# Splitting two weight blocks on ScalarE and VectorE, a third far block of statistics on ScalarE, and a shorter bound at the turn

**Trace summary.** How to read it: one execution, slowest core, us unless ns; L and a number is a source line. 1 busy time by engine, 2 the same in 40 slices (tenths; PEclk the granted TensorE clock), 3 DMA queues, 4 the chain that set the end, 5 groups by cost and what they waited for, 6 DMA issues and landing times.

```text
span 363.5 us, 27691 instructions; the slowest of 8 cores (360.6 to 363.5 us)
## 1 busy us (share of the span) xinstructions
PE 325.3 (89%) x12197; PEld 319.1 (88%) x12197; DVE 316.8 (87%) x1449; ACT 210.1 (58%) x643; POOL 130.9 (36%) x336
## 2 busy tenths in 40 slices
PE   0024599999999999999999999999999999999996
PEld 0013379999999999999999999999999999999995
DVE  1768888998999989999898899999999999989996
ACT  2049915565656656566565665656656566566662
POOL 2029635334343343433434423232232322323220
PEclk9999999999999999999999999999999999999999
DMA  6999900000000000000000001001101001110011
GB/s 188 330 341 330 310 5 5 2 1 0 1 1 0 1 1 0 1 1 0 1 0 0 3 32 33 32 22 33 33 32 33 22 32 34 33 33 22 32 34 34
DMA packets 10109, 18.64 MB, mean 51 GB/s; under 512 B 1248, under 2 KB 7776, under 8 KB 9696
## 3 DMA queue, kind: packets, MB, share of 16 engines
q1 hardware_dynamic: 9936, 18.35, 15.4%
q10 hardware_dynamic: 144, 0.00, 0.0%
HBM read 13.64 MB, written 4.72 MB: 50 GB/s over the span
## 4 chain that ended last, share of the span: by engine, by line
PE 47%; DVE 30%; DMA 8%; POOL 5%; issue 5%; SPq 3%; ACT 0%; DVEq 0%; POOLq 0%
PE bank L824 34%; PE bank_last L824 11%; DMA far<-x_far 8%; DVE total L710 8%; DVE rows L717 8%; DVE parts L678 8%; DVE centred L736 4%; POOL added L454 3%; PE bank L799 2%; DVE parts L698 2%; SPq L321 1%; SPq L315 1%; POOL scales L371 1%; SPq L318 1%; DVE powers L703 0%
## 5 line engine op out<-in xcount | busy, mean ns | idle before, releaser
L824 PE MATMUL bank<-parts,w_lo 128*128 128x48 f16 x4512 | 237.3, 183 | 1.0 <-issue 0.6
L824 PE MATMUL bank<-parts,w_hi 128*128 128x48 f16 x4512 | 237.0, 183 | 0.0
L824 PEld LDWEIGHTS bank<-parts,w_lo 128*128 128x128 f16 x4512 | 192.9, 96 | 1.2 <-issue 0.7
L824 PEld LDWEIGHTS bank<-parts,w_hi 128*128 128x128 f16 x4512 | 192.5, 96 | 0.0
L824 PE MATMUL bank_last<-parts,w_lo 128*128 128x48 f16 x1504 | 86.3, 183 | 0.0
L710 DVE TENSOR_REDUCE total<-bank 128x48 f32<-128x96 f32 x282 | 71.0, 252 | 16.1 <-PE bank L824 16.0
L824 PE MATMUL bank_last<-parts,w_hi 128*128 128x48 f16 x1504 | 81.0, 183 | 0.0
L824 PEld LDWEIGHTS bank_last<-parts,w_hi 128*128 128x128 f16 x1504 | 64.4, 96 | 0.0
L824 PEld LDWEIGHTS bank_last<-parts,w_lo 128*128 128x128 f16 x1504 | 64.3, 96 | 0.0
L517 ACT ACTIVATE bank_last<-seeds,scales 128x96 f32<-128x96 f32 x94 | 32.3, 343 | 42.4 <-DVE total L710 42.4
L510 ACT ACTIVATE bank<-seeds,scales 128x288 f32<-128x288 f32 x94 | 46.4, 493 | 10.1 <-POOL scales L371 10.1
(11 more groups left out here) (136 smaller groups left out, 352.3 us busy)
## 6 DMA issues: line engine op xcount, KB each, us to landing
x<-x_own SPq DMA_DIRECT2D x3, 1536.0 KB, 21.3
out<-x SPq DMA_DIRECT2D x48, 96.0 KB, 1.7
w_raw<-w_t SPq DMA_DIRECT2D x8, 512.0 KB, 10.4
far<-x_far SPq DMA_DIRECT2D x7, 576.0 KB, 29.4
far<-x_far SPq DMA_DIRECT2D x3, 192.0 KB, 18.8
bias_sb<-bias ACTq DMA_DIRECT2D x1, 4.0 KB, 5.7
```

Of the source, the lines that this page charges most:

```text
L824: return pe.matmul(acc(t, o), weights(w, o, k), moving(t, k), start=False, stop=(w is w_hi and k == K - 1 and o == BOUNDS[group_of(o) + 1] ...
```

**Starting point.**

| what | value |
| --- | --- |
| median of 3 runs | 364.26 us (363.69 to 365.51) |
| the profiled execution: its own time | 365.4 us |
| its span on the slowest core (core 1) | 363.5 us |
| spans of all cores | 360.6 to 363.5 us |
| TensorE matmuls busy | 325.3 us, 89% |
| VectorE busy | 316.8 us, 87% |
| ScalarE busy | 210.1 us, 58% |
| GpSimd busy | 130.9 us, 36% |
| granted TensorE clock | 1.000 on all cores |

**Task.**

```python
Wm = W[:, :, (kh - 1) // 2, 0]                      # 1024 x 1024
def step(carry, x):
    new = relu(einsum('oc,ncw->now', Wm, carry) + bb) + x
    return (new, new)
xs = moveaxis(gn(x), 2, 0)
_, ys = scan(step, xs[0], xs[1:])                   # down, 47 steps
down = concatenate([xs[:1], ys], axis=0)
_, ys2 = scan(step, down[-1], down[:-1], reverse=True)   # up, 47 steps
return x + moveaxis(concatenate([ys2, down[-1:]]), 0, 2)
```

**Change tried.**

- Weight blocks 1 and 3: ScalarE makes the high part straight from the raw block, in one pass with the scale, and VectorE makes the low part (raw times scale minus high) behind its first and second load of the own half. GpSimd makes the other six low parts.
- ScalarE takes the far blocks 1, 3 and 5 in place of 3 and 4. The two roots of the weight norms come behind its second far block, ahead of the third.
- VectorE takes the weight maxima and the line's maximum at far block 4 (before, at 5 and 6), the moments of ScalarE's far blocks 1 and 3 at block 6, and those of block 5 at block 7.
- The first fillers are 24 (before, 20), and start behind two moments (before, three).
- At the turn the bound is one GpSimd operation behind the root, with a gain and an addend made ahead of it (before, three operations).

```diff
--- before.py
+++ after.py
@@ -29,7 +29,7 @@
 ORDER = ((0, 0), (0, 1), (0, 2), (1, 0), (1, 1), (1, 2), (0, 3, "lo"),
          (2, 0), (3, 0), "ready 0", (2, 1), (3, 1), "ready 1", (2, 2), (3, 2), "ready 2", "norm",
          (0, 3, "hi"), (1, 3), (2, 3), (3, 3), "ready 3")
-WARM = ((20, 3), (4, K), (10, K))
+WARM = ((24, 2), (4, K), (10, K))
 DOWN = H - 1
 STEPS = 2 * DOWN
 SEGMENTS = STEPS // 2 + 1
@@ -46,9 +46,11 @@
 FAR_STATS = H * COLS // BN_LEN
 STATS = OWN_LOADS + FAR_STATS
 MOMENT = 3
-ACT_FAR = (3, 4)
+ACT_FAR = (1, 3, 5)
+DVE_LOW = (1, 3)
+POOL_LOW = tuple(k for k in range(K) if k not in DVE_LOW)
 DVE_FAR = tuple(k for k in range(K) if k not in ACT_FAR)
-GRAM_BEFORE, LINE_AT = 5, 6
+GRAM_BEFORE, LINE_AT = 4, 4
 FAR_LEN = H * COLS
 FP16_TOP = 2.0 ** 14
 LEAST_MAX = 2.0 ** -60
@@ -137,6 +139,7 @@
         bias_far = sb("bias_far", [P, 1])
         down_add = sb("down_add", [P, 1])
         turn_base = sb("turn_base", [P, 1])
+        turn_gain = sb("turn_gain", [P, 1])
         turn_add = sb("turn_add", [P, 1])
         up_base = sb("up_base", [P, 1])
         up_far = sb("up_far", [P, ROWS_SEEN - 1])
@@ -375,9 +378,9 @@
 
             place_scales(0)
 
-            for k in range(K):
+            for n, k in enumerate(POOL_LOW):
                 pool.wait_ge(w_hi_ready, k + 1)
-                pool.wait_ge(w_scaled, k + 1)
+                pool.wait_ge(w_scaled, n + 1)
                 pool.tensor_tensor(w_lo[:, k, :], w_raw[:, k, :], w_hi[:, k, :], ALU.subtract).then_inc(w_lo_ready, 1)
 
             pool.wait_ge(w_norm_ready, 1)
@@ -417,21 +420,29 @@
             def next_bound(j):
 
                 pool.wait_ge(root_ready, j)
+                gain = scales[:, j, GAIN:GAIN + 1]
                 if j < ROWS_SEEN - 1:
                     more = down_add[:, :]
                 elif j == ROWS_SEEN - 1:
-                    keep_norm(j)
-                    pool.wait_ge(norm_known, j)
-                    pool.tensor_scalar(turn_add[:, :], norms[:, j:j + 1], w_gain[:, :], turn_base[:, :], ALU.mult, ALU.add).then_inc(turn_known, 1)
-                    pool.wait_ge(turn_known, 1)
-                    more = turn_add[:, :]
+                    pool.wait_ge(turn_known, 2)
+                    gain, more = turn_gain[:, :], turn_add[:, :]
                 else:
                     more = up_add[:, DOWN - 1 - j:DOWN - j]
-                pool.tensor_scalar(bound[:, j + 1:j + 2], roots[:, j % 2:j % 2 + 1], scales[:, j, GAIN:GAIN + 1], more, ALU.mult, ALU.add
+                pool.tensor_scalar(bound[:, j + 1:j + 2], roots[:, j % 2:j % 2 + 1], gain, more, ALU.mult, ALU.add
                                    ).then_inc(bound_ready, 1)
+                if j == ROWS_SEEN - 1:
+                    keep_norm(j)
+
+            def turn_gains():
+
+                j = ROWS_SEEN - 1
+                pool.tensor_scalar(turn_gain[:, :], scales[:, j, UNSIGMA:UNSIGMA + 1], w_gain[:, :], scales[:, j, GAIN:GAIN + 1], ALU.mult, ALU.add
+                                   ).then_inc(turn_known, 1)
+                pool.tensor_scalar(turn_add[:, :], bias_norm[:, :], w_gain[:, :], turn_base[:, :], ALU.mult, ALU.add).then_inc(turn_known, 1)
 
             def row_bounds():
 
+                pool.wait_ge(norm_known, ROWS_SEEN - 1)
                 pool.tensor_scalar(up_far[:, :], norms[:, 0:ROWS_SEEN - 1], w_gain[:, :], up_base[:, :], ALU.mult, ALU.add).then_inc(up_step, 1)
                 pool.tensor_scalar(up_near[:, :], norms[:, 1:ROWS_SEEN], gain_next[:, :], 1.0, ALU.mult, ALU.mult).then_inc(up_step, 1)
                 pool.wait_ge(up_step, 2)
@@ -482,6 +493,8 @@
                     keep_norm(segment(t))
                 if t % 2 == 0 and t + 1 < DOWN:
                     scale_rstd(segment(t + 1))
+                if t % 2 == 0 and segment(t + 1) == ROWS_SEEN - 1:
+                    turn_gains()
                 if t == DOWN - 1:
                     row_bounds()
                 if measured(t):
@@ -520,10 +533,13 @@
 
             act.wait_ge(scale_ready, 1)
             for k in range(K):
+                if k in DVE_LOW:
+                    act.activation(w_hi[:, k, :], w_raw[:, k, :], ACT.Copy, scale=scale[:, :]).then_inc(w_hi_ready, 1)
+                    continue
                 act.activation(w_raw[:, k, :], w_raw[:, k, :], ACT.Copy, scale=scale[:, :]).then_inc(w_scaled, 1)
-                act.wait_ge(w_scaled, k + 1)
+                act.wait_ge(w_scaled, POOL_LOW.index(k) + 1)
                 act.activation(w_hi[:, k, :], w_raw[:, k, :], ACT.Copy).then_inc(w_hi_ready, 1)
-                if k == 1:
+                if k == 2:
                     place_bias(0)
 
 
@@ -538,10 +554,11 @@
                                bias=far_neg[:, n:n + 1], accum_out=bn[:, k, OWN_LOADS, 2:3]).then_inc(far_squared, 1)
                 act.activation(bn[:, k, OWN_LOADS, 1:2], far_neg[:, n:n + 1], ACT.Copy, scale=-1.0).then_inc(far_read, 1)
                 act.wait_ge(far_squared, n + 1)
-            act.wait_ge(tallies_summed, 1)
-            act.activation(w_norm[:, 0:2], tally_sum, ACT.Sqrt).then_inc(w_norm_ready, 1)
-            act.wait_ge(gain_spread_ready, 1)
-            act.activation(w_norm[:, 2:3], gain_spread, ACT.Sqrt).then_inc(w_norm_ready, 1)
+                if n == 1:
+                    act.wait_ge(tallies_summed, 1)
+                    act.activation(w_norm[:, 0:2], tally_sum, ACT.Sqrt).then_inc(w_norm_ready, 1)
+                    act.wait_ge(gain_spread_ready, 1)
+                    act.activation(w_norm[:, 2:3], gain_spread, ACT.Sqrt).then_inc(w_norm_ready, 1)
             act.wait_ge(last_primed, 1)
             place_last_bias(0)
             act.wait_ge(vars_summed, 1)
@@ -606,6 +623,11 @@
                 dve.wait_ge(own_loaded[n], 16)
                 for k in range(K):
                     dve.bn_stats(bn[:, k, n, :], x[:, n * OWN_ROWS:(n + 1) * OWN_ROWS, k, :]).then_inc(own_done, 1)
+                if n < len(DVE_LOW):
+                    k = DVE_LOW[n]
+                    dve.wait_ge(w_hi_ready, k + 1)
+                    dve.scalar_tensor_tensor(out=w_lo[:, k, :], in0=w_raw[:, k, :], scalar=scale[:, :], in1=w_hi[:, k, :], op0=ALU.mult,
+                                             op1=ALU.subtract).then_inc(w_lo_ready, 1)
             dve.wait_ge(own_done, OWN_LOADS * K)
 
             def channel_moments(k):
@@ -643,9 +665,11 @@
                     if n == 0 and k == LINE_AT:
                         dve.wait_ge(gain_lined, 1)
                         dve.tensor_reduce(line_top[:, :], gain_line, AXIS.X, ALU.max).then_inc(line_found, 1)
+                    if n == 0 and k == K - 2:
+                        for k_act in ACT_FAR[:-1]:
+                            channel_moments(k_act)
                     if n == 1 and k == K - 1:
-                        for k_act in ACT_FAR:
-                            channel_moments(k_act)
+                        channel_moments(ACT_FAR[-1])
             channel_moments(K - 1)
```

**Effect.** Slower: a run takes 1.2% more time than it did.

The changed kernel took 368.87 us (median of 6 runs, 368.39 to 370.13), against 364.84 us for the kernel before beside it (6 runs). The ratio is 1.0120, 95% interval 1.0103 to 1.0137: slower by 1.2%. Forecast was 367.0 us from 364.3, so the direction held and the size was too small.

A forecast was written before the change was run, and what follows sets the result against it. The prediction took the kernel's head to wait for the statistics, with the first step's matmuls behind the matmul of the means. Its sum was 364.3 + 3.4 (means later) - 0.7 (turn) = 367.0 us, range 365.6 to 368.9.

The forecast's parts named there:

- ScalarE's order: At the head, ScalarE stands at the root of the gain before its third far block, finishing block 5 near 51.7 us.
- when the fillers start: On TensorE at the head, fillers released by two moments start near 43.0 us instead of 44.53.
- VectorE's tallies of the weight maxima: On VectorE at the head, the tallies come about 0.8 us earlier.
- The splits: Two splits of 1024 added on VectorE, an estimated 1.25 us each, with waits for loads hiding most of both.
- the 24 fillers: On TensorE ahead of the matmul of the gain, twenty-four fillers take 5.3 us, to 48.3 us.
- the root behind it: ScalarE's root of the gain follows the fillers some 0.6 us later, near 48.9 us, where before it came at 49.51.
- the term for the means: At the head, the matmul of the means goes out near 52.8 us, 3.4 us later than before.
- the clock: TensorE idles some 4 us ahead of the means; nothing was added for it, but it widened the range upward.
- The turn: At the turn, two operations gone from the chain to the bound save the exponent's operation about 0.7 us once.
- A far block on ScalarE: At the head, one block of far statistics on ScalarE takes 2.7 us.

**Why the kernel became slower, and where the prediction fell short.**

**The main cause is ScalarE's order, as forecast.** ScalarE works through its list in order. The change put the root of the gain's norm ahead of ScalarE's third block of far statistics; that root needs a matmul behind TensorE's 24 fillers, matmuls whose results nothing reads (5.32 us on the profiled core). So the third block, which starts at 44.68 us without a wait for its data once the roots stand behind it, started at 50.25 us, VectorE idled 4.49 us for its statistics, and the matmul of the means, which the steps need, went out 4.3 us later than before (median over the cores, counted from the moment the weights' scale is known). With the two roots alone moved behind the third block, the kernel took 364.21 us, 0.9963 of the kernel before, and the loss was gone. The reverse edit, the roots put between the two far blocks of the kernel before, cost that kernel 4.7 us (370.21 against 365.50 us).

**The step that failed first: when the fillers start.** The prediction let them start 1.5 us sooner, since VectorE lost a far block and the waits for loads were to hide most of its two splits (the low parts of two weight blocks). They started 0.1 us sooner: they stand behind VectorE's tallies of the weight maxima, which came 0.6 us later, where 0.8 us sooner was forecast. The splits were priced at 1.25 us each, at the pace of the statistics beside them; on the profiled core they took 1.64 and 3.14 us, and each ended 1.08 us after a GpSimd subtraction that ran when it began. On cores where the first split met no such subtraction it took 1.27 us, the forecast price. So the pace was right, and what was missed is that VectorE stands still meanwhile. On all eight cores the second split began 9.4 to 9.8 us after the scale was known and ended 12.55 us after it, 1.08 us behind the same subtraction: its end followed GpSimd's list, and no longer the loads. The Trainium skill's page "SBUF — State Buffer", section "SBUF: two separate sides", states an exclusive lock between VectorE operations with two SBUF inputs and GpSimd operations that read SBUF; the split has two SBUF inputs, and this trace agrees: 3.14 us is the 2.06 us that were left of the subtraction, and 1.08. The statistics, with one input, kept their pace (3.76 us for eight, 3.78 before). The fillers' start was mis-sized by 1.4 us; the 24 fillers then took 5.0 us (median of the cores) where 5.3 was forecast. So the matmul of the gain came 0.5 us later than before, where 0.6 us sooner was forecast for the root behind it, and the term for the means, forecast at 3.4 us, measured 4.3 us.

**The second: nothing was added for the clock.** The prediction saw the 4 us in which TensorE idles ahead of the means and left the price open. The recorded granted clock fell to 0.50 in that gap, the 1.2 GHz level, and on all cores the steps began at it: the first 48 matmuls took 1.79 us in place of 1.22. With 30 more fillers in the gap the clock stayed at 1.000 and the same matmuls took 1.22 us (1.62 in the changed kernel run beside it), the stretch from the means to the steps 3.34 us in place of 4.03. About 1.1 us of the changed kernel is this; against the kernel before it is a little less, since there, too, three of eight cores took 4.0 us from the means to the steps. The Trainium skill's page "TensorE: Matmul & The Clock Gate", section "What's actually happening", has a half-rate state of 1.2 GHz that idleness brings on; the record of 0.50 behind the gap agrees. The pace of the matmuls adds one thing: on two of the cores, the profiled one among them, all 24 fillers ahead of the gap already ran at 0.22 us each (24 in 5.32 us), as fillers do behind it at the record of 0.50 (10 in 2.29 us), and on the other six all but the last few did. With the roots behind the third block, and so without the gap, fillers as slow as these were followed by faster ones (4 in 0.60 us, where the changed kernel took 1.01). So on some cores the gap kept TensorE at the lower level more than it brought it down.

**What held.** The turn: two operations fewer on the bound's path were forecast to save 0.7 us; the exponent's wait of 0.69 us is gone, and the spacing there went from 7.24 to 6.51 us. A far block on ScalarE was priced at 2.7 us and took 2.73 (50.25 to 52.98).

**The sum as measured:** the steps start 4.4 us later (30.74 to 35.12 us after the scale), the first 48 matmuls add 0.6, the turn gives back 0.7: 4.3 us, where the ratio of 1.012 says 4.4, the medians are 4.0 apart, and the forecast said 2.7.

**What does not explain the loss against the kernel before:** the splits on VectorE, though they made the forecast fall short. With them given back to GpSimd and ScalarE the kernel still took 369.66 us, 1.0114 of the kernel before; the steps started only 0.5 us sooner, since the Gram blocks of the weights then came later and VectorE waited for them (0.79 us on the profiled core). The 24 fillers by themselves do not either: they are in the version that took 364.21 us.

**What to carry to other kernels.**

When work moves ahead of other work on an engine that runs in order, follow what the moved wait depends on to its end: here a one-column root waited on a matmul behind fillers that nobody reads, and everything behind the root inherited that wait. An idle stretch of TensorE ahead of its long run needs a price of its own (here about 1.1 us), read from the matmul pace behind it. And an operation that is moved next to another engine's should be priced with that engine running, not by the pace of its neighbours in the list.

**What the runs showed of the hardware that was not expected.**

- A VectorE operation with two SBUF inputs that begins during a GpSimd subtraction shows the wait as its own duration: the same split took 1.27 us free and up to 3.15 us behind one. It works both ways: some subtractions, 2.13 us otherwise, took 3.07 us.
- The granted-clock record and the matmul pace can differ. With the roots between the two far blocks of the kernel before, core 4 has 1.00 in every window from 44 to 62 us, but its first 48 matmuls took 1.94 us, as on cores whose record says 0.50. Fillers took 0.22 us each in the kernel before at a record of 1.00, and 0.12 us each at the same record where 16 or 30 more of them stood behind the matmul of the gain. The pace of a known matmul is the safer reading.
